# Two expert layers: the next expert's row transposes one block later, and Pool's weight halving behind all five scatters

## The chip, the cores and the metric

The kernel runs on one core of a Trainium2 chip. The metric is device time in microseconds (us) for one launch; the median of three timed runs of the kernel before was 1044.2 us (1043.35 to 1045.22). The profile is one further execution.

## The reference, cut to what matters

The reference is a block of four residual steps on x (16 x 112 tokens of width 256): cross attention over a context of 375 keys, a mixture of experts, a second cross attention, and a second mixture of experts. The two mixtures are the places of the change. Both have 8 experts of hidden width 1024, and every token goes to two of them:

```
# layer 0, per expert e, rows xg gathered by the router (at most 560)
h = gelu(xg @ w1[e] + b1[e]);  y = h @ w2[e] + b2[e];  x[token] += gate * y
# layer 1
h = silu(x @ w1[e]) * (x @ w3[e]);  y = h @ w2[e];     x[token] += w * y
```

All of it is float32. The kernel makes each product from two halves of each operand (an upper half rounded to the PE's reduced format and the remainder), with three matmuls per product.

## The kernel before

The program is written by hand per engine: each engine has its own list of work, in order, and semaphores join them. TensorE is called PE here, VectorE DVE, ScalarE ACT, GpSimd Pool, SyncE SP. The order of the work around the change is fixed by the loops of `pe_experts`, `act_experts`, `dve_experts`, `pool_experts` and `sp_experts`; all run over the experts, and layer 0 and layer 1 use the same loops.

One expert has these stages.

1. Its rows (up to 560, in five pieces c = 0 to 4, the last of 48 rows) are read from a DRAM scratch into XG by SP (L1852). PE transposes them in three groups (`transposes`, L514): pieces 0 and 1, pieces 2 and 3, piece 4. Below they are T0, T2 and T4. ACT copies each group out of PSUM as the upper half XGH (`gathered_hi`, L835) and DVE writes the remainder XGL (`gathered_lo`, L1332). All three belong to the expert that comes next, and are done while PE works on the present one.
2. `hidden` (matmuls at L323): two halves of the columns, eight blocks of 128 hidden units each, so 16 units per expert, numbered gi. In layer 0 a unit is six matmuls, and ACT applies the gelu (L847) into a ring GT of six buffers. In layer 1 a unit has twelve, ACT applies silu (L850) and DVE multiplies (L1342). DVE then writes the upper half HTH of the unit (L1346, a cast); the lower half HTL is written by DVE (L1349) or by Pool (L1602). Pool has the odd units but the first odd one, so seven of 16. ACT may fill a GT buffer again only when the lower half of the unit six before is written.
3. `rows_out` (L323, and L563 where the fifth block is empty): five blocks of output rows, each 24 matmuls from HTH, HTL and the second weight. Block 0 waits for the lower halves of the first eight units, block 2 for those of all 16.
4. Each block leaves PSUM by DVE (`rows_done`, L1359 or L1361), in layer 0 is scaled on ACT (`rows_gated`, L857), and Pool adds it to the result by an indirect DMA (`rows_added`, L1614), a scatter.

Weights come in chunks of 128 x 1024. SP loads one into one of four staging buffers WG (`sp_chunk`, L1717), ACT writes the upper half WH (L716), and the remainder WL is made by DVE (L953), or by Pool for every fourth chunk (L1520). "Pool's halving" is that last instruction. SP may load the chunk after next-but-two into a staging buffer only when the remainder of the chunk in it is made. In the output part of each expert, ACT and the two others treat two chunks in layer 0 and four in layer 1, of which Pool has one.

SP's list for an expert reads: the rows of the expert after next (which waits until the scatters of the expert before have landed), then the chunks, of which the last in layer 0 waits for Pool's halving.

Of the kernel before, what the change touches and what calls it, by code (L numbers as in the profile page):

```python
# [15 lines left out]
E, F = 8, 1024  # L16
# [29 lines left out]
NPT = 8  # L46
NY = 4
NG = 6

CHUNKS0 = ((0, 4), (4, 4), (8, 4), (12, 3), (15, 1))  # L50
CHUNKS1 = ((0, 3), (3, 3), (6, 3), (9, 3), (12, 2), (14, 2))
# [17 lines left out]
def build_kernel(nc, x, ctx_n, ctx_t, mask, bmask, wq, wk, wv, wo, wrt, w1, b1, w2, b2, gw, v1, v2, v3, const, out):  # L69
    top = ExitStack()  # L70
    with top:
# [427 lines left out]
        def pe_experts(e, layer, between=None):  # L499
            base, per, mats = (0, 4, 1) if layer == 0 else (4 * E, 6, 2)  # L500
            XG, XGH, XGL, HTH, HTL, GT = ebufs[layer]

            def transposes(ex, c0):
                u, n = ex % 2, min(2, 5 - c0)
                bk = pe_bank(e, ("g", layer, ex, c0), xgl[layer], 3 * ex + c0 // 2 + 1)
                if ex or c0 == 0:
                    e.wait_ge(d_xg[u], xg_landed(layer, ex))
                else:
                    e.wait_ge(d_xg_first[c0 // 2 - 1], 16 * (layer + 1))
                r = rows_of(c0)  # L510
                for c in range(c0, c0 + n):
                    for k in range(2):
                        o = (c - c0) * r + k * n * r
                        t = e.transpose(ps[:, bk, o:o + r], XG[0:r, u, c, k * 128:(k + 1) * 128], ident[0:r, 0:r])  # L514
                t.then_inc(full(bk), 1)

            def hidden(ex, hf, width):
                cols = slice(hf * HALF, hf * HALF + width)
                for f in range(8):
                    for w in range(mats):  # L520
                        un = ((ex * 2 + hf) * 8 + f) * mats + w
                        bk = un % 4
                        if un >= 4:
                            if layer == 0:
                                e.wait_ge(g_act[0], un - 3)
                            elif w == 0:
                                e.wait_ge(g_act[1], (un - 4) // 2 + 1)
                            else:
                                e.wait_ge(g_mul, (un - 4) // 2 + 1)
                        pairs = []  # L530
                        for k in range(2):
                            c = base + per * ex + 2 * w + k
                            hi, lo = chunk(c)
                            if hf == 0 and f == 0:
                                e.wait_ge(*wl_of(c))
                            pairs.append(((hi[:, f * 128:(f + 1) * 128], lo[:, f * 128:(f + 1) * 128]), (XGH[:, k, cols], XGL[:, k, cols])))
                        three(ps[:, bk, 0:width], pairs, e).then_inc(h_mm[layer], 1)

            def rows_out(ex, c, full):
                n = 5 * ex + c  # L540
                bk = 4 + n % 2
                if n >= 2:
                    e.wait_ge(y_out[layer], n - 1)
                if layer == 1 and ex == E - 1 and c == 0:
                    e.wait_ge(o_y, 1)
                if c == 0:
                    for k in range(2):
                        e.wait_ge(*wl_of(base + per * ex + per - 2 + k))
                if c in (0, 2):
                    n_dve, n_pool = hl_of((ex * 2 + c // 2) * 8 + 7)  # L550
                    e.wait_ge(hl_dve[layer], n_dve)
                    e.wait_ge(hl_pool[layer], n_pool)
                pairs = []
                r = rows_of(c)
                toks = slice(c * RB, c * RB + r)
                for k in range(8):
                    hi, lo = chunk(base + per * ex + per - 2 + k // 4)
                    o = slice((k % 4) * D, (k % 4 + 1) * D)
                    pairs.append(((HTH[:, k, toks], HTL[:, k, toks]), (hi[:, o], lo[:, o])))
                if full:  # L560
                    three(ps[0:r, bk, 0:D], pairs, e).then_inc(y_mm[layer], 1)
                else:
                    e.matmul(ps[0:r, bk, 0:D], pairs[7][0][0], pairs[7][1][0], start=True, stop=True).then_inc(y_mm[layer], 1)  # L563

            for c0 in (0, 2, 4):
                transposes(0, c0)
            for ex in range(E):
                if ex == 0:
                    e.wait_ge(r_fl, layer + 1)
                e.wait_ge(xgl[layer], 3 * ex + 2)  # L570
                hidden(ex, 0, HALF)
                e.wait_ge(xgl[layer], 3 * (ex + 1))
                with e.If(e.value_load(fl[0:1, layer, ex:ex + 1], min_val=0, max_val=1)):
                    hidden(ex, 1, HALF)
                with e.Else():
                    hidden(ex, 1, NARROW - HALF)
                for c in range(4):
                    if ex + 1 < E and c in (0, 2):
                        transposes(ex + 1, c)
                    rows_out(ex, c, True)  # L580
                if ex + 1 < E:
                    transposes(ex + 1, 4)
                with e.If(e.value_load(fl[0:1, layer, ex:ex + 1], min_val=0, max_val=1)):
                    rows_out(ex, 4, True)
                with e.Else():
                    rows_out(ex, 4, False)
                if between and ex == E - 2:
                    between()
# [237 lines left out]
        def act_experts(e, layer, between=None):  # L826
# [39 lines left out]
            for ex in range(E):  # L866
                for hf in range(2):
                    for f in range(8):
                        activated((ex * 2 + hf) * 8 + f)
                        n = side_chunk(layer, ex, hf, f)  # L870
                        if n is not None:
                            act_weights_hi(e, n)
                last = layer == 0 and ex == E - 1
                for c in range(5):
                    if ex + 1 < E and c in (0, 2, 4):
                        gathered_hi(ex + 1, c)
                    if layer == 0:
                        rows_gated(ex, c)
                    n = base + per * ex + 10 + c
                    if c < per - 2 and n < NCHUNK and not last:  # L880
                        act_weights_hi(e, n)
                for c in range(per - 2 if last else 0):
                    act_weights_hi(e, base + per * ex + 10 + c)
                if between and ex == E - 2:
                    between()
# [433 lines left out]
        def dve_experts(e, layer, between=None):  # L1319
# [51 lines left out]
            for ex in range(E):  # L1371
                for hf in range(2):
                    for f in range(8):
                        halves((ex * 2 + hf) * 8 + f)
                        n = side_chunk(layer, ex, hf, f - 2)
                        if n is not None:
                            lo(n)
                last = layer == 0 and ex == E - 1
                for c in range(5):
                    if ex + 1 < E and c in (0, 2, 4):  # L1380
                        gathered_lo(ex + 1, c)
                    rows_done(ex, c)
                    if c < per - 2 and not last:
                        lo(base + per * ex + 10 + c)
                for c in range(per - 2 if last else 0):
                    lo(base + per * ex + 10 + c)
                if between and ex == E - 2:
                    between()
# [201 lines left out]
        def pool_experts(e, layer, between=None):  # L1590
# [3 lines left out]
            def lo(n):  # L1594
                if n % 4 == 3 and n < NCHUNK:
                    pool_weights_lo(e, n)
# [26 lines left out]
            for ex in range(E):  # L1623
                for hf in range(2):
                    for f in range(8):
                        if by_pool((ex * 2 + hf) * 8 + f):
                            halves_lo((ex * 2 + hf) * 8 + f)
                        n = side_chunk(layer, ex, hf, f - 2)
                        if n is not None:
                            lo(n)  # L1630
                last = layer == 0 and ex == E - 1
                for c in range(5):
                    rows_added(ex, c)
                    if c < per - 2 and not last:
                        lo(base + per * ex + 10 + c)
                for c in range(per - 2 if last else 0):
                    lo(base + per * ex + 10 + c)
                if between and ex == E - 2:
                    between()
# [381 lines left out]
```

## Time and profile before

| | before |
|---|---|
| median of three timed runs | 1044.2 us |
| profiled execution, its own time | 1040.72 us |
| its span, first to last instruction | 1038.9 us |
| PE busy | 917.7 us, 88% |
| DVE busy | 686.5 us, 66% |
| ACT busy | 542.8 us, 52% |
| Pool busy | 463.2 us, 45% |
| mean granted TensorE clock | 0.943 |

The profiled execution lies 3.5 us below the median. A busy time is a sum over the whole program, which has four stages with different limits: the first attention to about 383 us, the experts of layer 0 to about 600 us, the second attention to about 715 us, the experts of layer 1 to the end. A DVE or Pool instruction that is held up after it has begun counts as busy in the profile, so that its duration shows the hold.

### The profile page before, as it was taken

How to read it: one execution, taken by the hardware profiler on the slowest of the kernel's cores; microseconds unless marked ns; L12 is line 12 of the kernel's file. 1: busy time of each engine (PE TensorE's matmuls, PEld its weight loads, DVE VectorE, ACT ScalarE, POOL GpSimd, SP SyncE). 2: the span in 40 equal slices, each digit the busy share in tenths (PEclk: the TensorE clock that was granted, in tenths of full speed). 3: DMA queues.
4: the chain of work that ended last, by engine and by line, in shares of the span. 5: the costliest groups of instructions: out<-in, count | busy, mean ns of one | idle time of the engine just before them, and what ended most of it. 6: DMA issues, size and time to landing. Idle time of an engine off the chain costs nothing. (4 is left out here: it accounts for less than half of the span.)

```text
span 1038.9 us, 22775 instructions
## 1 busy us (share of the span) xinstructions
PE 917.7 (88%) x7879; PEld 839.4 (81%) x7879; DVE 686.5 (66%) x1947; ACT 542.8 (52%) x1208; POOL 463.2 (45%) x446
## 2 busy tenths in 40 slices
PE   4889999999999839999999849854999999999997
PEld 4778778878887628999999827644999999999987
DVE  6466676675667647776677648675677788787443
ACT  3578888887888735555565524311333433343220
POOL 2033234242413345767666632564355455545514
PEclk8799999999999959999999969965999999999999
DMA  7878888886776057878867576536254335334101
GB/s 193 167 205 199 202 203 198 253 196 180 192 170 161 30 163 202 206 180 204 210 181 188 120 199 182 180 121 226 81 138 117 94 115 136 100 106 123 22 5 23
DMA packets 110036, 160.22 MB, mean 154 GB/s; under 512 B 11600, under 2 KB 98992, under 8 KB 107984
## 3 DMA queue, kind: packets, MB, share of 16 engines
q1 hardware_dynamic: 95968, 140.16, 49.8%
q0 software_dynamic: 13936, 18.33, 8.9%
q8 instruction: 78, 1.28, 0.5%
q14 instruction: 54, 0.44, 0.1%
HBM read 103.45 MB, written 56.96 MB: 154 GB/s over the span
## 5 line engine op out<-in xcount | busy, mean ns | idle before, releaser
L323 PE MATMUL ps<-XGH,WH 128*128 128x280 f32 (+1 forms) x768 | 220.3, 287 | 3.2 <-DVE GT L1342 2.2
L323 PE MATMUL ps<-XGL,WH 128*128 128x280 f32 (+1 forms) x768 | 221.6, 288 | 0.0
L323 PE MATMUL ps<-XGH,WL 128*128 128x280 f32 (+1 forms) x768 | 221.2, 288 | 0.0
L1218 DVE CUSTOM_DVE_ANT_0 NS<-ps,negm 112x375 f32<-112x375 f32 x256 | 137.9, 545 | 87.9 <-PE ps L429 84.9
L1602 POOL TENSOR_TENSOR HTL<-GT,HTH 128x280 fp32r<-128x280 f32 x112 | 115.5, 1033 | 165.0 <-DVE HTH L1346 165.0
L775 ACT ACTIVATE PP<-NS,MN 112x375 f32<-112x375 f32 x256 | 156.7, 613 | 3.2 <-DVE MN L1218 2.7
L323 PE MATMUL ps<-WH,HTH 128*128 128x256 f32 (+1 forms) x536 | 152.4, 284 | 2.4 <-DVE XG L1359 2.4
L323 PEld LDWEIGHTS ps<-XGH,WH 128*128 128x128 f32 x768 | 147.9, 193 | 4.1 <-DVE GT L1342 2.8
L323 PE MATMUL ps<-WL,HTH 128*128 128x256 f32 (+1 forms) x536 | 150.6, 281 | 0.0
L323 PE MATMUL ps<-WH,HTL 128*128 128x256 f32 (+1 forms) x536 | 150.0, 280 | 0.0
L323 PEld LDWEIGHTS ps<-XGH,WL 128*128 128x128 f32 x768 | 148.0, 193 | 0.0
L323 PEld LDWEIGHTS ps<-XGL,WH 128*128 128x128 f32 x768 | 147.6, 192 | 0.0
L437 PE MATMUL ps<-cst,PP 112*125 112x112 f32 x768 | 134.5, 284 | 12.2 <-ACT PP L775 10.2
L437 PEld LDWEIGHTS ps<-cst,PP 112*125 112x125 f32 x768 | 110.9, 190 | 33.2 <-ACT PP L775 28.3
L781 ACT ACTIVATE PT<-ps 125x336 f32<-125x336 f32 x256 | 115.5, 451 | 16.0 <-PE ps L437 15.5
L1346 DVE CAST HTH<-GT 128x280 fp32r<-128x280 f32 x256 | 108.7, 432 | 17.3 <-ACT GT L847 12.8
L850 ACT ACTIVATE GT<-ps 128x280 f32<-128x280 f32 x128 | 51.8, 404 | 130.7 <-PE ps L323 128.4
L429 PE MATMUL ps<-KST,QST 96*112 96x376 f32 x256 | 104.4, 409 | 1.6 <-DMA KST<-k_scratch 1.6
L323 PEld LDWEIGHTS ps<-WH,HTH 128*128 128x128 f32 (+1 forms) x536 | 99.2, 185 | 3.0 <-DVE XG L1359 2.9
L323 PEld LDWEIGHTS ps<-WL,HTH 128*128 128x128 f32 (+1 forms) x536 | 99.3, 185 | 0.0
L323 PEld LDWEIGHTS ps<-WH,HTL 128*128 128x128 f32 (+1 forms) x536 | 99.3, 185 | 0.0
L1560 POOL TENSOR_TENSOR CL<-CT,CH 128x752 fp32r<-128x752 f32 x14 | 25.1, 1789 | 147.3 <-ACT CH L729 147.3
(211 smaller groups left out, 1879.4 us busy)
## 6 DMA issues: line engine op xcount, KB each, us to landing
WG<-in_v SPq DMA_DIRECT2D x48, 512.0 KB, 3.8
KST<-k_scratch SPq DMA_DIRECT2D x48, 376.0 KB, 5.6
WG<-in_w SPq DMA_DIRECT2D x32, 512.0 KB, 5.0
k_scratch<-KHL SPq DMA_DIRECT2D x64, 188.0 KB
CT<-in_ctx_t SPq DMA_DIRECT2D x32, 375.0 KB, 7.2
xg_scratch<-zero SPq DMA_DIRECT2D x8, 1289.8 KB, 9.7
xg_scratch<-zero SPq DMA_DIRECT2D x16, 586.2 KB, 8.9
XG<-xg_scratch SPq DMA_DIRECT2D x14, 536.0 KB, 3.7
```

The costliest lines, as they stand in the source:

```text
L323: m = e.matmul(out_ap, l, r, start=n == 0, stop=n == len(steps) - 1)
L429: e.matmul(ps[0:S, n % 3, 0:KP], QST[0:ROWS_KQ, b // 2 % 2, up, j, o:o + S], KST[0:ROWS_KQ, b % 2, j, :], start=True, stop=True).then_inc( ...
L437: t = e.transpose(ps[0:KC, 3 + n % 2, c * S:(c + 1) * S], PP[:, n % 4, c * KC:(c + 1) * KC], ident[0:S, 0:S])
L775: e.activation(PP[:, n % 4, :], NS[:, n % 4, :], ACT.Exp, bias=MN[:, n % 4:n % 4 + 1], scale=-1.0).then_inc(exp_done, 1)
L781: e.activation(PT[:, n % NPT, :], ps[0:KC, 3 + n % 2, 0:3 * S], ACT.Copy).then_inc(cp_done, 1)
L850: e.activation(GT[:, gi % NG, :], ps[:, 2 * gi % 4, 0:HALF], ACT.Silu).then_inc(g_act[1], 1)
L1218: e.tensor_tensor_reduce(out=NS[:, n % 4, :], in0=ps[0:S, n % 3, 0:KEYS], in1=negm[:], scale=1.0, scalar=3.0e38, op0=ALU.add, op1=ALU.min, ...
L1346: e.tensor_copy(HTH[:, f, cols], g).then_inc(hh[layer], 1)
L1560: e.tensor_tensor(CL[:], CT[:, b % 2, :, :], CH[:], ALU.subtract).then_inc(cl_done, 1)
L1602: e.tensor_tensor(HTL[:, f, cols], GT[:, gi % NG, :], HTH[:, f, cols], ALU.subtract).then_inc(hl_pool[layer], 1)
```

## The change

`TURNED` maps an output block to the group of transposes that stands ahead of it. T0 stood ahead of block 0 and now stands ahead of block 1; T2 stood ahead of block 2 and now stands ahead of block 3; T4 stays ahead of block 4. The copies on ACT and the remainders on DVE go along. On Pool, the halving of a weight chunk stood between the scatters (behind scatter 1 in layer 0 and for the experts of even number in layer 1, behind scatter 3 for the others) and now stands behind scatter 4.

```
+TURNED = {1: 0, 3: 2, 4: 4}
...
                 for c in range(4):
-                    if ex + 1 < E and c in (0, 2):
-                        transposes(ex + 1, c)
+                    if ex + 1 < E and c in TURNED:
+                        transposes(ex + 1, TURNED[c])
                     rows_out(ex, c, True)
...
-                    if ex + 1 < E and c in (0, 2, 4):
-                        gathered_hi(ex + 1, c)
+                    if ex + 1 < E and c in TURNED:
+                        gathered_hi(ex + 1, TURNED[c])
...
-                    if ex + 1 < E and c in (0, 2, 4):
-                        gathered_lo(ex + 1, c)
+                    if ex + 1 < E and c in TURNED:
+                        gathered_lo(ex + 1, TURNED[c])
...
-                last = layer == 0 and ex == E - 1
                 for c in range(5):
                     rows_added(ex, c)
-                    if c < per - 2 and not last:
-                        lo(base + per * ex + 10 + c)
-                for c in range(per - 2 if last else 0):
+                for c in range(per - 2):
                     lo(base + per * ex + 10 + c)
```

On Pool, two experts of layer 0 before (HTL are lower halves of hidden units, x_scratch the scatters, WL the halving of a chunk; x7 means seven in a row):

```order
L1602 TENSOR_TENSOR HTL<-GT,HTH 128x280 x7
L1614 DMA x_scratch<-XG 1792x256 x2
L1520 TENSOR_TENSOR WL<-WG,WH 128x1024
L1614 DMA x_scratch<-XG 1792x256 x3
L1602 TENSOR_TENSOR HTL<-GT,HTH 128x280 x7
L1614 DMA x_scratch<-XG 1792x256 x2
```

The same place of the changed kernel (its lines are three higher):

```order
L1605 TENSOR_TENSOR HTL<-GT,HTH 128x280 x7
L1617 DMA x_scratch<-XG 1792x256 x5
L1523 TENSOR_TENSOR WL<-WG,WH 128x1024
L1605 TENSOR_TENSOR HTL<-GT,HTH 128x280 x7
L1617 DMA x_scratch<-XG 1792x256 x5
L1523 TENSOR_TENSOR WL<-WG,WH 128x1024
```

The halving has moved from between the scatters to directly ahead of the next expert's lower halves.

On DVE, the output part of one expert of layer 0 before (XGL are the remainders of the next expert's rows, XG the output blocks):

```order
L1346 CAST HTH<-GT 128x280
L1332 TENSOR_TENSOR XGL<-ps,XGH 128x2x256
L1359 TENSOR_TENSOR XG<-ps,B 128x256
L953 TENSOR_TENSOR WL<-WG,WH 128x1024
L1359 TENSOR_TENSOR XG<-ps,B 128x256
L1332 TENSOR_TENSOR XGL<-ps,XGH 128x2x256
L1359 TENSOR_TENSOR XG<-ps,B 128x256 x2
```

And in the changed kernel:

```order
L1349 CAST HTH<-GT 128x280
L1362 TENSOR_TENSOR XG<-ps,B 128x256
L956 TENSOR_TENSOR WL<-WG,WH 128x1024
L1335 TENSOR_TENSOR XGL<-ps,XGH 128x2x256
L1362 TENSOR_TENSOR XG<-ps,B 128x256 x2
L1335 TENSOR_TENSOR XGL<-ps,XGH 128x2x256
L1362 TENSOR_TENSOR XG<-ps,B 128x256
```

Each remainder has moved behind one output block, as the transposes have on PE.

## Rows read from the trace of the kernel before

**Rows 1.** Busy us of each engine (instructions), PEclk, DMA, by stretch.

```profile
383.00:600.00 217.00, 202.59 (x1647) 199.20 (x1647) 150.03 (x292) 119.03 (x227) 142.14 (x105) 0.97 0.74 189
715.00:1039.00 324.00, 311.09 (x2480) 303.38 (x2480) 213.55 (x427) 104.99 (x198) 148.75 (x110) 0.98 0.37 99
```

**Rows 2.** Waits of PE in layer 0: total us, times, longest.

```profile
PE ps L514 <- DMA XG<-xg_scratch: 14.1, 5, 10.3
PE ps L323 <- DVE XG L1359: 2.4, 1, 2.4
```

**Rows 3.** Waits of PE in layer 1, the same columns.

```profile
PE ps L323 <- DVE GT L1342: 2.2, 3, 1.3
```

**Rows 4.** Timeline of PE, layer 0: T2 of experts 1 to 6, two waits.

```profile
409.86 0.37 PE L323 MATMUL ps<-WH,HTH 128*128 128x256 f32 x1 [2.43 <-DVE XG L1359]
...
435.06 0.60 PE L514 MATMUL ps<-cst,XG 128*128 128x128 f32 x4
...
459.29 0.60 PE L514 MATMUL ps<-cst,XG 128*128 128x128 f32 x4
...
479.16 0.63 PE L514 MATMUL ps<-cst,XG 128*128 128x128 f32 x4 [1.58 <-DMA XG<-xg_scratch]
...
485.29 0.60 PE L514 MATMUL ps<-cst,XG 128*128 128x128 f32 x4
...
510.73 0.60 PE L514 MATMUL ps<-cst,XG 128*128 128x128 f32 x4
...
535.51 0.60 PE L514 MATMUL ps<-cst,XG 128*128 128x128 f32 x4
...
560.58 0.60 PE L514 MATMUL ps<-cst,XG 128*128 128x128 f32 x4
```

**Rows 5.** Timeline of Pool: last lower half of experts 1 to 6.

```profile
432.65 0.79 POOL L1602 TENSOR_TENSOR HTL<-GT,HTH 128x280 fp32r<-128x280 f32 x1 [0.94 <-DVE HTH L1346]
...
458.37 0.79 POOL L1602 TENSOR_TENSOR HTL<-GT,HTH 128x280 fp32r<-128x280 f32 x1 [0.94 <-DVE HTH L1346]
...
482.11 0.79 POOL L1602 TENSOR_TENSOR HTL<-GT,HTH 128x280 fp32r<-128x280 f32 x1 [0.94 <-DVE HTH L1346]
...
508.05 0.79 POOL L1602 TENSOR_TENSOR HTL<-GT,HTH 128x280 fp32r<-128x280 f32 x1 [0.94 <-DVE HTH L1346]
...
534.05 0.80 POOL L1602 TENSOR_TENSOR HTL<-GT,HTH 128x280 fp32r<-128x280 f32 x1 [0.95 <-DVE HTH L1346]
...
559.50 0.79 POOL L1602 TENSOR_TENSOR HTL<-GT,HTH 128x280 fp32r<-128x280 f32 x1 [0.95 <-DVE HTH L1346]
```

**Rows 6.** Busy us by engine while expert 3 is in its hidden part.

```profile
471.00:482.00 11.00, 9.42 (x83) 9.26 (x82) 10.76 (x21) 6.44 (x13) 7.46 (x8) 1.00 0.58 141
```

**Rows 7.** Timeline of Pool, end of expert 2.

```profile
464.62 2.98 POOL L1520 TENSOR_TENSOR WL<-WG,WH 128x1024 fp32r<-128x1024 f32 x1
...
471.51 1.54 POOL L1614 DMA_INDIRECT x_scratch<-XG  x1 [0.30 <-issue]
```

**Rows 8.** Timeline of DVE: instructions beside a halving of Pool, and alone.

```profile
465.58 0.42 DVE L1359 TENSOR_TENSOR XG<-ps,B 128x256 f32<-128x256 f32 x1 [0.24 <-PE ps L323]
...
743.73 1.22 DVE L953 TENSOR_TENSOR WL<-WG,WH 128x1024 fp32r<-128x1024 f32 x1
...
755.79 2.74 DVE L953 TENSOR_TENSOR WL<-WG,WH 128x1024 fp32r<-128x1024 f32 x1
...
763.49 0.31 DVE L1346 CAST HTH<-GT 128x280 fp32r<-128x280 f32 x1
...
799.30 2.81 DVE L1346 CAST HTH<-GT 128x280 fp32r<-128x280 f32 x1
```

**Rows 9.** Timeline of Pool, layer 1: the halvings beside those.

```profile
754.47 2.98 POOL L1520 TENSOR_TENSOR WL<-WG,WH 128x1024 fp32r<-128x1024 f32 x1
...
798.98 2.97 POOL L1520 TENSOR_TENSOR WL<-WG,WH 128x1024 fp32r<-128x1024 f32 x1
```

**Rows 10.** SP's queue at the end of expert 2: reads of rows for expert 4.

```profile
475.10 0.93 SPq L1852 DMA_DIRECT2D XG<-xg_scratch  x2
```

## The prediction, made before the changed kernel had run

> **What bounds the kernel now.** I began with the busy times by stretch. In the experts of layer 0 PE is busy for 202.6 of 217 us, in those of layer 1 for 311 of 324, at a granted clock of 0.97 and 0.98 [rows 1]. PE is the limit, and only the moments in which it stands can be won or added to. The waits of PE name them. In layer 0 it waits 14.1 us for gathered rows, 10.3 of it once, ahead of expert 0, which the change does not touch; the other four, 3.8 us, stand ahead of T0 in later experts, and the longest is 1.58. A further 2.4 is for DVE's output block in expert 0 [rows 2, 4]. In layer 1 it waits three times for DVE's product, 2.2 us in all and 1.3 at most [rows 3].
>
> Then I looked for what comes close behind PE. In the timelines of layer 0, Pool's last lower half of an expert ends at 433.44, 459.16, 482.90, 508.84, 534.85 and 560.29 [rows 5], and the T2 that now stands ahead of block 2 starts at 435.06, 459.29, 485.29, 510.73, 535.51 and 560.58 [rows 4]. Block 2 needs that lower half. The margins are 1.62, 0.13, 2.39, 1.89, 0.66 and 0.29 us: DVE and Pool together run just ahead of PE. They have no slack of their own: in 11 us of the hidden part of expert 3 DVE shows 10.76 busy, against 7.46 of Pool [rows 6]. A good part of DVE's time there is being held up by Pool, as the next rows show.
>
> **What a halving on Pool costs DVE.** A DVE remainder of a weight chunk takes 1.22 us alone. One that began at 755.79, while Pool's halving ran from 754.47 to 757.45, took 2.74: it ended 1.1 after the halving, so it got nothing done before. A cast takes 0.31 alone and took 2.81 beside the halving of 798.98 to 801.95, and ended 0.16 after it [rows 8, 9]. An output block, which DVE reads from PSUM, took its 0.42 at 465.58, inside the halving of 464.62 to 467.60 [rows 7, 8]. So between the output blocks, where the halving stands now, it holds up little, and among casts and remainders it stops DVE for as long as it lasts. The Trainium skill says this as a rule (page "SBUF — State Buffer", section "Who interferes with whom"): the second ports of DVE are shared with GpSimd and locked for a whole instruction, for casts and for instructions with two SBUF inputs, while one with a single SBUF input outside the two-port modes goes free. The three rows agree. Taken at its word, a halving of 2.98 would stop DVE for up to 2.98, and the sum below would be 4.7 larger than with the 2.2 taken from rows.
>
> **The change, part by part.** No instruction is added or removed.
>
> *Pool's halving in layer 0.* The five scatters no longer have it between them; the last now begins at 471.51 and ends at 473.05 [rows 7], and comes up to 1.9 us earlier. Behind it stands the halving and behind that the next expert's lower halves. DVE is then in casts and remainders without a pause. Its loss d lies between 1.5 (2.74 less 1.22: the instruction that began 1.3 us into a halving) and 2.98 (all of the halving). A cast that met one at its start lost 2.5; DVE will be inside an instruction of 0.3 or so when Pool begins, so I take d = 2.2. Queued behind the stopped instruction are DVE's remaining halves and one weight remainder, and for DVE wait Pool (which needs its casts), ACT (by the ring of six) and PE at blocks 0 and 2. As the two engines have no pause later in the hidden part, all of d is still there at the last lower half.
>
> *T0 and T2 a block later.* T0 now has 2.9 us more ((485.29 - 479.16 - 0.4) / 2 for one block): the four waits of 3.8 in all go away. Block 2 now comes where T2 started, and T2 behind it. So per expert the program moves by (end of the last lower half + d) less (start of T2): with d = 2.2 that is 0.58, 2.07, -0.19, 0.31, 1.54 and 1.91 for experts 1 to 6, in sum 6.2 us later. The gain of the waits is in these numbers already, since the starts of T2 contain them. In expert 0 no moved halving is ahead, block 2 still waits until 409.86 for DVE, and T2, which used to lie inside that wait, now comes after: 0.4 (estimate, from its 0.60 for four overlapping transposes). Expert 7 has no transposes left to move; I put it at 0.8, between nothing and the 1.7 that expert 6 would have without T2's share. Layer 0: 6.2 + 0.4 + 0.8 = 7.4 us later.
>
> *ACT and DVE* do the copies of T0 and T2 a block later. T2 is followed by block 3, T4 and block 4, over 3 us, and its copy and remainder are short beside that (nothing).
>
> *SP.* In layer 0 its last chunk of an expert waits for the halving, and behind it stand the reads of rows, now at 475.10 [rows 10]. These wait for the scatters, which land up to 1.9 us earlier; the halving would end near 474. So the reads go out at the same time as now, and T0 asks for them 2.9 later (nothing; the price if not is rival 2).
>
> *Layer 1.* PE needs DVE's product, with four PSUM banks of room. For odd experts the halving stands ahead of the last scatter already and costs the 2.2 us of waits; it moves one scatter back. For even experts it moves from between the output blocks (754.47) to the same place. Each of six boundaries (the seventh has the overflow block behind it) then costs between nothing and 1.3; the mean of the three is 0.73. A scatter later, DVE is one or two units further on, with PE's banks no emptier, so I take 0.5 each: 3.0 less the 2.2 of now, 0.8 later, with bounds of -2.2 and +5.6.
>
> The sum is 7.4 + 0.8 = 8.2 us. On the profiled execution that is 1040.7 + 8.2 = 1048.9, and on the median of the timed runs, which lies 3.5 higher, 1052.4.
>
> **The rivals.**
>
> 1. *The halving is absorbed and the waits are won: faster.* If DVE makes up for the halving before block 2, T0's 3.8 and layer 1's 2.2 go and 0.4 comes: 1038.6. The layer-0 terms balance at d near 1.0. For it: the margins of experts 1, 3 and 4 are 1.6 to 2.4. Against: 0.13 to 0.66 for the other three, and 10.76 busy of 11.
>
> 2. *The rows come late as well.* A chunk of 512 KB now goes out right ahead of the reads of rows. At the 189 GB/s of the stretch it takes 2.8 us, so the rows would land near 481.5 in expert 3, where T0 would ask at 477.58 + 2.9 = 480.5. Most of that hides in the wait for the lower halves; with half a us left in each of six experts it is 3 more: 1055.4.
>
> 3. *Pool sets the pace, not DVE.* Pool's lower halves start when scatters and halving are done. It is free at 473.05 now; with the scatters 1.9 earlier and 2.98 of halving behind them it would be free about 1 later. With 0.8 in place of 2.2 as d, the six terms are -2.2, and with 0.4, 0.3 for expert 7 and 0.8 for layer 1 the sum is -0.7: 1043.5, no change. Against: in rows 6 it is DVE that has no idle time.
>
> **How the numbers follow.** Forecast 1052.4, chance 0.63; its own range is 1045 to 1059. Rival 1 has 0.14, rival 2 0.08, rival 3 0.15. With d = 1.5 and -2.2 in layer 1 the sum is 2.0 + 0.4 - 2.2 = 0.2 (1044.4); with d = 2.98, 1.7 for expert 7 and 5.6 it is 10.9 + 0.4 + 1.7 + 5.6 = 18.6 (1062.8). The range 1042 to 1060 leaves out rival 1 and the far end of the upper bound. About 0.2%, 2.1 us, is what a measurement of this kernel can tell from no change. Faster by more than that: rival 1 and a little of rival 3, 0.16. Within: most of rival 3 and the low end of the forecast, 0.14. Slower: 0.70.
>
> **What would show it.** In the profile of the changed kernel, PE's waits for gathered rows in layer 0 should fall to the first 10.3; new waits of 1 to 2 us should stand at blocks 0 or 2, for HTL of Pool or DVE, in experts 2, 5 and 6 above all; a DVE cast or remainder of 2 to 3 us should stand at the start of each hidden part, beside L1523. In layer 1 the waits for the product should be up to six. If those long DVE instructions are there and PE does not wait behind them, rival 1 is right and I have overrated how full DVE is. If T0 still waits for rows, it is rival 2.

## The result, and the profile after

| kernel | median us | lowest to highest | runs | ratio to before (95% interval) |
|---|---|---|---|---|
| before, on the same chip | 1045.34 | 1041.27 to 1048.12 | 10 | 1 |
| changed | 1057.92 | 1052.68 to 1060.88 | 9 | 1.0117 (1.0094 to 1.014) |

The changed kernel is slower by 12.6 us where 8.2 were forecast. The time lies inside the range of 1042 to 1060. The profiled execution took 1060.07 us (span 1058.2, granted clock 0.946), 2.2 above its median, while the one of before lay 4.6 under the median of this measurement. So the two profiles are 19.3 us apart, more than the medians, and a part of that is not the change: by the starts of the hidden parts (PE's first matmul of each, at L323 before and L326 after) 3.5 us are lost ahead of the first expert, where nothing was edited.

Busy time by stretch in the changed kernel (columns as in [rows 1]; the third stretch is the hidden part of expert 3, beside [rows 6]):

```profile
383.00:610.00 227.00, 206.66 (x1647) 200.40 (x1647) 171.66 (x293) 117.27 (x227) 140.31 (x104) 0.97 0.69 179
730.00:1058.00 328.00, 313.20 (x2480) 304.40 (x2480) 218.47 (x427) 105.93 (x198) 147.98 (x110) 0.98 0.36 97
478.00:489.00 11.00, 10.01 (x85) 9.67 (x84) 10.79 (x20) 5.74 (x12) 6.70 (x6) 1.00 0.53 165
```

DVE, the third of the busy times, has the same work in layer 0 as before and shows 171.7 us of it, held instructions included, in place of 150.0. PE, the first, rises by 4 with the same number of matmuls. The granted clock is that of before.

Waits of PE in layer 0 and in layer 1 of the changed kernel (engine, line, what was waited for: us in total, times, longest), which answer to [rows 2] and [rows 3]:

```profile
PE ps L517 <- DMA XG<-xg_scratch: 10.4, 1, 10.4
PE ps L326 <- POOL HTL L1605: 7.8, 13, 2.9
PE ps L326 <- issue: 2.8, 2, 2.0
PE ps L326 <- ACT GT L850: 2.8, 4, 0.7
PE ps L517 <- DVE XGL L1335: 0.2, 1, 0.2
```

```profile
PE ps L326 <- DVE GT L1345: 4.8, 6, 1.1
```

The four waits of T0 for rows are gone; only the first 10.4 are left. In their place stand thirteen waits for Pool's lower halves, four for ACT's GT (L850), and in layer 1 six for the product in place of three. The cause is in the timelines of Pool and DVE at the end of expert 2 (start, duration, instruction, idle time ahead of it and what ended it):

```profile
476.05 1.37 POOL L1617 DMA_INDIRECT x_scratch<-XG  x1 [0.30 <-issue]
476.97 2.86 POOL L1523 TENSOR_TENSOR WL<-WG,WH 128x1024 fp32r<-128x1024 f32 x1
480.79 0.79 POOL L1605 TENSOR_TENSOR HTL<-GT,HTH 128x280 fp32r<-128x280 f32 x1 [0.96 <-DVE HTH L1349]
```

```profile
475.85 0.30 DVE L1349 CAST HTH<-GT 128x280 fp32r<-128x280 f32 x1
476.18 0.45 DVE L1352 TENSOR_TENSOR HTL<-GT,HTH 128x280 fp32r<-128x280 f32 x1
476.55 3.46 DVE L1349 CAST HTH<-GT 128x280 fp32r<-128x280 f32 x1
480.04 0.45 DVE L1352 TENSOR_TENSOR HTL<-GT,HTH 128x280 fp32r<-128x280 f32 x1
```

The cast of 0.30 us takes 3.46 when the halving stands beside it and ends 0.18 after the halving. Pool's next lower half waits for that very cast (0.96 us of idle time, "DVE HTH L1349"). What it costs PE is seen in the timeline of PE one expert earlier (expert 2), with Pool's last lower half ahead of it in a fence of its own:

```profile
465.13 0.79 POOL L1605 TENSOR_TENSOR HTL<-GT,HTH 128x280 fp32r<-128x280 f32 x1 [0.94 <-DVE HTH L1349]
```

```profile
458.04 0.38 PE L326 MATMUL ps<-XGH,WH 128*128 128x232 f32 x1 [0.70 <-ACT GT L850]
459.25 0.36 PE L326 MATMUL ps<-WH,HTH 128*128 128x256 f32 x1 [0.28 <-POOL HTL L1605]
...
466.07 0.35 PE L326 MATMUL ps<-WH,HTH 128*128 128x256 f32 x1 [0.50 <-POOL HTL L1605]
466.26 0.28 PE L326 MATMUL ps<-WL,HTH 128*128 128x256 f32 x1
466.38 0.28 PE L326 MATMUL ps<-WH,HTL 128*128 128x256 f32 x1
```

PE stops late in the hidden part (458.04, no PSUM bank drained yet), at block 0 (459.25) and at block 2 (466.07). Block 2 begins 0.15 us after the lower half that it needs has ended at 465.92. Then 0.19 us pass between its first two matmuls against 0.12 between later ones.

Experts 1 to 5 of layer 0 now all take 26.5 us from hidden part to hidden part (26.57, 26.51, 26.54, 26.52, 26.69), where before they took 24.2 to 26.0. That evenness is the mark of another limit: DVE and Pool set the pace, and PE, the limit before, waits for them a little in several places.

### The profile page after: what moved, and what is told of

It is laid out like the page before. It is cut to its first block and busy times, and to the rows that moved or that the text cites. A ratio compares the mean times of both kernels' runs of the same rounds, so it can differ in the third digit from the quotient of the medians.

```text
span 1058.2 us, 22775 instructions
## 1 busy us (share of the span) xinstructions
PE 924.7 (87%) x7879; PEld 841.2 (79%) x7879; DVE 710.8 (67%) x1947; ACT 542.6 (51%) x1208; POOL 465.0 (44%) x446
## 5 line engine op out<-in xcount | busy, mean ns | idle before, releaser
L326 PE MATMUL ps<-XGH,WH 128*128 128x280 f32 (+1 forms) x768 | 221.7, 289 | 11.1 <-DVE GT L1345 4.8
L326 PE MATMUL ps<-XGL,WH 128*128 128x280 f32 (+1 forms) x768 | 221.5, 288 | 0.0
L326 PE MATMUL ps<-XGH,WL 128*128 128x280 f32 (+1 forms) x768 | 221.3, 288 | 0.2 <-issue 0.2
L326 PE MATMUL ps<-WH,HTH 128*128 128x256 f32 (+1 forms) x536 | 153.6, 286 | 7.8 <-POOL HTL L1605 7.8
L326 PEld LDWEIGHTS ps<-XGH,WH 128*128 128x128 f32 x768 | 147.9, 193 | 14.3 <-DVE GT L1345 6.2
L326 PE MATMUL ps<-WL,HTH 128*128 128x256 f32 (+1 forms) x536 | 150.5, 281 | 0.0
L326 PE MATMUL ps<-WH,HTL 128*128 128x256 f32 (+1 forms) x536 | 150.1, 280 | 0.0
L326 PEld LDWEIGHTS ps<-XGH,WL 128*128 128x128 f32 x768 | 148.0, 193 | 0.4 <-issue 0.4
L326 PEld LDWEIGHTS ps<-XGL,WH 128*128 128x128 f32 x768 | 147.7, 192 | 0.0
L1349 DVE CAST HTH<-GT 128x280 fp32r<-128x280 f32 x256 | 133.5, 531 | 14.6 <-ACT GT L850 10.2
L326 PEld LDWEIGHTS ps<-WH,HTH 128*128 128x128 f32 (+1 forms) x536 | 99.1, 185 | 10.2 <-DVE XG L1362 7.5
L326 PEld LDWEIGHTS ps<-WL,HTH 128*128 128x128 f32 (+1 forms) x536 | 99.4, 185 | 0.0
L326 PEld LDWEIGHTS ps<-WH,HTL 128*128 128x128 f32 (+1 forms) x536 | 99.3, 185 | 0.0
```

Of the source, the lines that this page charges most:

```text
L326: m = e.matmul(out_ap, l, r, start=n == 0, stop=n == len(steps) - 1)
L1349: e.tensor_copy(HTH[:, f, cols], g).then_inc(hh[layer], 1)
```

## The experiments

Theory A: a halving on Pool that stands where DVE works from SBUF holds DVE up for its length, and neither engine has slack. Theory B: the loss comes from the transposes (T2 behind block 2, the copies behind an output block), and the halving is absorbed. Theory C (rival 3): it is Pool's longer list, not DVE's stop. Every edit below is made to the changed kernel; ratios are to the kernel before on the same chip. The first four share 29 runs of it (median 1044.67), the last four another 29 (1046.0).

| kernel | median us | runs | ratio (95% interval) |
|---|---|---|---|
| Pool's move alone | 1060.72 | 6 | 1.0156 (1.0115 to 1.0196) |
| late transposes alone | 1044.93 | 12 | 1.0003 (0.9978 to 1.0027) |
| Pool's move in layer 1 only | 1048.57 | 12 | 1.0037 (1.0013 to 1.0061) |
| all halvings on DVE | 1042.4 | 12 | 0.9969 (0.9948 to 0.9991) |
| the same, transposes as before | 1045.03 | 12 | 0.999 (0.9966 to 1.0015) |
| the same, T0 late alone | 1042.09 | 11 | 0.997 (0.9952 to 0.9988) |
| moved halvings cut to a quarter | 1042.69 | 12 | 0.9969 (0.9951 to 0.9987) |
| moved halvings made twice | 1091.47 | 5 | 1.0452 (1.0426 to 1.0479) |

**Each part alone.** The first kernel keeps Pool's move and puts the transposes back:

```
-TURNED = {1: 0, 3: 2, 4: 4}
+TURNED = {0: 0, 2: 2, 4: 4}
```

> Only the halvings stand behind the five scatters; the transposes are where they were before. Theory A (Pool's halving stops DVE's casts at the start of the hidden part, and DVE and Pool have no slack there): as slow as the changed kernel, 1055 to 1061 us against 1045.3 before, with PE waiting for lower halves at blocks 0 and 2 of layer 0 and six waits for DVE's product in layer 1. Theory B (the later transposes cost the time, since T2 leaves the cover of a wait and the next expert's rows come later): the time of before, 1044 to 1047.

The second keeps the late transposes and puts Pool's loop back:

```
+                last = layer == 0 and ex == E - 1
                 for c in range(5):
                     rows_added(ex, c)
-                for c in range(per - 2):
+                    if c < per - 2 and not last:
+                        lo(base + per * ex + 10 + c)
+                for c in range(per - 2 if last else 0):
                     lo(base + per * ex + 10 + c)
```

> Only the transposes, copies and remainders are a block later; Pool's halvings are where they were before. Theory A: 1041 to 1045 us: the four waits for gathered rows (3.8) go, 0.4 comes in expert 0, and where the last lower half sets the pace a little of it is given back; layer 1 keeps its three waits of 2.2. Theory B: 1054 to 1059.

Pool's move alone gives the whole loss (1.0156), the transposes alone give nothing (1.0003). Theory B falls. With Pool's move alone PE waits eight times for ACT's GT, and only twice, 1.2 us in all, for the lower halves that were expected at blocks 0 and 2. T0's waits for rows are there again:

```profile
PE ps L517 <- DMA XG<-xg_scratch: 16.9, 7, 10.4
PE ps L326 <- ACT GT L850: 5.4, 8, 1.1
```

With the transposes alone, waits of PE in layer 0 and three of those for lower halves in its timeline:

```profile
PE ps L517 <- DMA XG<-xg_scratch: 11.4, 2, 10.3
PE ps L326 <- POOL HTL L1605: 4.0, 4, 2.9
```

```profile
464.31 0.36 PE L326 MATMUL ps<-WH,HTH 128*128 128x256 f32 x1 [0.36 <-POOL HTL L1605]
...
489.33 0.36 PE L326 MATMUL ps<-WH,HTH 128*128 128x256 f32 x1 [0.46 <-POOL HTL L1605]
...
539.68 0.36 PE L326 MATMUL ps<-WH,HTH 128*128 128x256 f32 x1 [0.33 <-POOL HTL L1605]
```

This is where the 3.8 us of T0's waits [rows 2] go without any halving in the way: 1.1 stays as a wait for rows, and 1.15 comes back ahead of block 2, which now asks for the lower halves a T2 earlier, with some 0.25 of slower start behind each of the three. What is left is under 1 us, and layer 1 takes it back: PE waits there twice for the remainder XGL, 0.46 each (at 836.51 and 910.40), which it did not before, and from its second hidden part to its eighth that layer takes 237.4 us where before took 235.8.

**One layer alone.** Pool's move in layer 1, Pool's old loop in layer 0, late transposes in both:

```
+                late = layer == 1 or ex == E - 1
                 for c in range(5):
                     rows_added(ex, c)
-                for c in range(per - 2):
+                    if c < per - 2 and not late:
+                        lo(base + per * ex + 10 + c)
+                for c in range(per - 2 if late else 0):
                     lo(base + per * ex + 10 + c)
```

> The changed kernel, with the halvings put back between the scatters in layer 0 alone. Theory A: layer 0 as with the transposes alone (about 3 us under before), layer 1 as in the changed kernel (3 to 5 over before): 1044 to 1049 us. The stretch of layer 1 is 5 us longer than before in its profile, that of layer 0 no longer than before. Theory B: 1054 to 1059.

Against before this is 0.0037, 3.9 us (1.4 to 6.4), and against the late transposes alone 0.0034, 3.6 us. The profile puts it in layer 1: from the second hidden part to the eighth it takes 239.9 us against 235.8 before, 4.1 more where 5 was expected, while layer 0, from its first hidden part to its last output block, takes 205.8 against 205.9. The changed kernel, in a measurement of its own, has 0.008 more than this one, 8.4 us: the part of layer 0. The ratios are each uncertain by about 0.0024, and so their differences by more. The six waits are the same as in the changed kernel:

```profile
PE ps L326 <- DVE GT L1345: 4.9, 6, 1.1
```

**The halving's length.** If DVE is held for as long as the halving lasts, the loss must follow its size. In one kernel the moved halvings take only 256 of the 1024 columns (it leaves out the other remainders), in another each is made twice:

```
-            e.tensor_tensor(WL[n % NR][:], WG[:, n % NSTG, :], WH[n % NR][:], ALU.subtract).then_inc(wl_pool, 1)
+            e.tensor_tensor(WL[n % NR][:, 0:width], WG[:, n % NSTG, 0:width], WH[n % NR][:, 0:width], ALU.subtract).then_inc(wl_pool, 1)
...
-                    lo(base + per * ex + 10 + c)
+                    lo(base + per * ex + 10 + c, 256)
```

> The changed kernel, with the moved halvings of Pool cut to the first 256 of 1024 columns; three quarters of these remainders are left out. Theory A: DVE is stopped for 0.6 to 0.8 us in place of 2.2 to 2.7, so layer 0 comes out near what the late transposes alone gave and layer 1 loses its six waits for the product: 1041 to 1047 us. If the place in the list costs the time whatever the length (SP's chunk and reads queued behind it, Pool starting its lower halves late): 1053 to 1059.

```
             e.wait_ge(wh_done, n + 1)
+            if twice:
+                e.tensor_tensor(WL[n % NR][:], WG[:, n % NSTG, :], WH[n % NR][:], ALU.subtract).then_inc(tw, 1)
+                Chain.tw += 1
+                e.wait_ge(tw, Chain.tw)
```

> The changed kernel, with each moved halving of Pool made twice, one after the other. Theory A: DVE is stopped for some 5 us in place of 2.6 at 13 boundaries. In layer 0 all of the further 2.5 comes through in seven experts (17 us), in layer 1 at six boundaries up to 2.5 each (10 to 15): 1078 to 1092 us. If only the place costs: 1057 to 1062.

0.9969 for a quarter, 1.0117 for one, 1.0452 for two. The loss rises with the length, and with a quarter of a halving it is gone, although DVE is held for longer there than was expected: the cast below loses 1.5 us (1.80 less 0.30), not 0.6 to 0.8. Pool and DVE at the end of expert 2, with a quarter:

```profile
472.36 1.37 POOL L1617 DMA_INDIRECT x_scratch<-XG  x1 [0.30 <-issue]
473.29 1.21 POOL L1523 TENSOR_TENSOR WL<-WG,WH 128x256 fp32r<-128x256 f32 x1
```

```profile
472.87 1.80 DVE L1349 CAST HTH<-GT 128x280 fp32r<-128x280 f32 x1
474.70 0.45 DVE L1352 TENSOR_TENSOR HTL<-GT,HTH 128x280 fp32r<-128x280 f32 x1
```

and with two:

```profile
483.46 2.88 POOL L1525 TENSOR_TENSOR WL<-WG,WH 128x1024 fp32r<-128x1024 f32 x1
486.42 2.38 POOL L1528 TENSOR_TENSOR WL<-WG,WH 128x1024 fp32r<-128x1024 f32 x1
```

```profile
483.05 3.46 DVE L1350 CAST HTH<-GT 128x280 fp32r<-128x280 f32 x1
486.55 2.56 DVE L1353 TENSOR_TENSOR HTL<-GT,HTH 128x280 fp32r<-128x280 f32 x1
489.02 0.51 DVE L1350 CAST HTH<-GT 128x280 fp32r<-128x280 f32 x2
```

Each halving shown holds exactly one DVE instruction, and the held one ends 0.2 to 0.3 us after it; the second halving holds the remainder of 0.45 for 2.56. In layer 1 of the kernel with two, PE waits seven times for the product:

```profile
PE ps L327 <- DVE GT L1346: 16.3, 7, 2.9
```

With a quarter there is no such wait in layer 1. The Trainium skill's rule (page "SBUF — State Buffer", section "Who interferes with whom"), that GpSimd and DVE lock the shared ports for a whole instruction and the other one blocks instead of going slower, agrees with these rows: one held instruction per halving, for all of it. The recorded starts are another matter: the held cast of 476.55 begins 0.42 ahead of its halving (see the last section).

**Without Pool.** All halvings go to DVE, each between output blocks as DVE's others are:

```
-            return (wl_pool, n // 4 + 1) if n % 4 == 3 else (wl_dve, n // 4 * 3 + n % 4 + 1)
+            return wl_dve, n + 1
...
-                if n % 4 != 3 and n < NCHUNK:
+                if n < NCHUNK:
                     dve_weights_lo(e, n)
...
-                if n % 4 == 3 and n < NCHUNK:
+                if n < 0:
                     pool_weights_lo(e, n)
```

> The changed kernel, with DVE making the halvings that Pool had (17 of 128 x 1024, at its place of the loop between output blocks). Theory A: no instruction of Pool is left that stops DVE for 2 to 3 us, and DVE has time between the output blocks: the waits for gathered rows and for DVE's product go, 1036 to 1042 us, under both kernels. Theory B: 1054 to 1059. A third theory (Pool's list, not DVE, sets the pace, since its lower halves start later behind the halving) also expects a time under before here, but in the changed kernel's profile DVE would not show casts of 3 us and no idle time.

The time, 1042.4, lies just above the 1036 to 1042 expected. DVE gets 1.22 us more for each chunk and is still better off. The casts by the costliest groups of before, of the changed kernel and of this one (busy us, mean ns of one | idle time ahead):

```profile
L1346 DVE CAST HTH<-GT 128x280 fp32r<-128x280 f32 x256 | 108.7, 432 | 17.3 <-ACT GT L847 12.8
```

```profile
L1349 DVE CAST HTH<-GT 128x280 fp32r<-128x280 f32 x256 | 133.5, 531 | 14.6 <-ACT GT L850 10.2
```

```profile
L1349 DVE CAST HTH<-GT 128x280 fp32r<-128x280 f32 x256 | 91.0, 363 | 18.1 <-ACT GT L850 13.7
```

The 256 casts take 24.8 us more in the changed kernel than before, and 17.7 less than before without Pool's halvings. PE's waits for rows and for the product go as the changed kernel was to make them go; a new one of about half a us stands at five hidden parts, for the remainder of T2's rows:

```profile
PE ps L326 <- DVE XGL L1335: 2.6, 5, 0.6
```

The same kernel was run with the two other orders of transposes, to see what these are worth once the halvings are out of the way:

```
-TURNED = {1: 0, 3: 2, 4: 4}
+TURNED = {0: 0, 2: 2, 4: 4}
```

> DVE makes all halvings, and the transposes are where they were before. Asked: what the later transposes are worth once no halving of Pool is in the way. With DVE making all and the transposes late, PE waited five times 0.5 us for the remainders of T2 at the start of a hidden part of layer 0. Theory A: those go; the waits for gathered rows are smaller than the 3.8 of before, since the scatters are no longer split by a halving and the reads of rows go out earlier: 1038 to 1043 us, within 3 of the kernel with late transposes (1042.4). If the late transposes gave the gain of that kernel: 1044 to 1047.

```
-TURNED = {1: 0, 3: 2, 4: 4}
+TURNED = {1: 0, 2: 2, 4: 4}
```

> DVE makes all halvings, T0 is a block later, T2 where it was before. Theory A: neither the waits for gathered rows nor those for T2's remainders are left in layer 0: 1037 to 1041 us, the lowest of all. If T2's place does not matter: 1042 as with both late.

The first missed its expectation: with the transposes as before it is no faster than before (0.999), and T0 waits for rows again, three times in the later experts of layer 0:

```profile
429.87 0.63 PE L517 MATMUL ps<-cst,XG 128*128 128x128 f32 x4 [0.35 <-DMA XG<-xg_scratch]
482.01 0.63 PE L517 MATMUL ps<-cst,XG 128*128 128x128 f32 x4 [1.58 <-DMA XG<-xg_scratch]
509.23 1.09 PE L517 MATMUL ps<-cst,XG 128*128 128x128 f32 x4 [2.82 <-DMA XG<-xg_scratch]
```

So freeing DVE wins nothing by itself that these runs can tell (0.9966 to 1.0015): where the lower halves are early, T0's rows are what PE waits for. With T0 late alone it is 0.997, as with both late, and not the 1037 to 1041 us expected: no effect of T2's place can be told. The five waits for T2's remainder are gone in its profile, and five for DVE's output block stand there instead (L566, 1.6 us in all). Whether late T0 is what makes the 0.2% between 0.999 and 0.997 stays open, as the intervals overlap. The kernels with all halvings on DVE and T0 late are the ones that beat both kernels, by 0.3% against before and 1.5% against the change.

## Why the prediction was right

**The hold: right, at nearly the size.** From the start of a hidden part to the end of Pool's last lower half, experts 1 to 6 took 17.09, 17.49, 17.02, 16.94, 17.54 and 18.19 us before and take 19.69, 19.66, 19.67, 19.65, 19.81 and 19.68 now: d is 2.60, 2.17, 2.65, 2.71, 2.27 and 1.49, 2.3 in the mean where 2.2 was taken. The held cast itself loses 3.2 (3.46 less 0.30), more than d: what makes up the rest (the halving between the output blocks costs nothing any more, and DVE had 0.24 of 11 us idle in [rows 6]) was not measured apart. So it is in part luck that d came out near 2.2: the estimate took the hold too small, 2.5 from one cast where the moved halvings cost 3.2, and made no allowance for what DVE makes up. The larger price of 2.98 would have put the sum at 12.9, beside the measured 12.6, but by a d that was not there.

**Layer 0: right in mechanism, a term was left out.** Experts 1 to 6 took 1.23, 2.31, 0.52, 1.11, 1.90 and 1.45 us more from block 4 to block 4, 8.5 in all where 6.2 were predicted. Put the measured d into the prediction's own formula and it gives 0.98, 2.04, 0.26, 0.82, 1.61 and 1.20, 6.9 in all. What is missing is 0.25 to 0.29 in each of the six. The formula let block 2 run at full pace from the moment in which the last lower half ends; in the rows above it starts 0.15 later, and its first matmuls are slower by some 0.1. With 2.07 for expert 7 (0.8 predicted) and -0.16 for expert 0 (0.4 predicted) layer 0 is 10.4 longer in the two profiles. By the runs it is 8.4 of the 12.6.

**T0's waits: they went, and were worth nothing.** The prediction had them inside the formula and did not count them as a gain, which was right: the transposes alone showed why, since the next wait, block 2's for the lower halves, stands right behind. The sum 7.4 did not rest on them.

**The waits' places: partly wrong.** I expected single waits of 1 to 2 us in experts 2, 5 and 6 above all. They are 0.2 to 0.9 us each, up to three in an expert, in experts 1 to 7 but expert 4, which has none; in four of them one is for ACT's GT late in the hidden part. The margins of [rows 4, 5] were right as a sum, but once the pace is DVE's the loss of each expert is set by its former period (24.2 to 26.0, now 26.5), not met at one place.

**Layer 1: the term that was mis-sized.** I took 0.5 us for each of six boundaries, 3.0 less the 2.2 of now. The six waits are 0.77, 0.70, 0.79, 1.06, 0.80 and 0.71, 4.8 in all:

```profile
782.80 0.40 PE L326 MATMUL ps<-XGH,WH 128*128 128x280 f32 x1 [0.77 <-DVE GT L1345]
...
895.14 0.40 PE L326 MATMUL ps<-XGH,WH 128*128 128x280 f32 x1 [1.06 <-DVE GT L1345]
```

Each costs about 0.25 us more than the idle time shown: the matmul of 782.80 starts 1.06 behind the one ahead of it and the next follows after 0.23, where 0.13 each is usual, so that 1.03 is lost and 0.77 recorded. That makes 6.3 against 2.9 of before by the same reckoning: 3.4. Measured from the second hidden part to the eighth it is 4.0 in the profiles, and 3.6 to 3.9 by the runs, not 0.8. The mean of the three waits of before, 0.73, which stood beside it, would have been the better price.

The step that failed is the size of the hold. In all nine waits, three before and six now, PE waits for what the held DVE instruction loses, less 2.07 or 2.08 us. Before, the cast of 799.30 [rows 8] lost 2.51, and the wait behind it was 0.43; a longer one, which the prediction's rows do not have, lost 3.37, and the wait was 1.29:

```profile
871.56 3.67 DVE L1346 CAST HTH<-GT 128x280 fp32r<-128x280 f32 x1
```

```profile
876.13 0.40 PE L323 MATMUL ps<-XGH,WH 128*128 128x280 f32 x1 [1.29 <-DVE GT L1342]
```

Now the six held instructions lose 2.8 to 3.1. At the first boundary it is 3.14 less 0.30, and 2.84 less 2.07 is the wait of 0.77:

```profile
778.27 0.45 DVE L1345 TENSOR_TENSOR GT<-ps,GT 128x280 f32<-128x280 f32 x1 [1.14 <-PE ps L326]
778.76 3.14 DVE L1349 CAST HTH<-GT 128x280 fp32r<-128x280 f32 x1
781.93 0.45 DVE L1352 TENSOR_TENSOR HTL<-GT,HTH 128x280 fp32r<-128x280 f32 x1
782.30 0.44 DVE L1345 TENSOR_TENSOR GT<-ps,GT 128x280 f32<-128x280 f32 x1
```

The product of 782.30 frees the bank for which PE starts at 782.80. So the room is the same wherever the halving stands, as the prediction had it (PE's banks no emptier), but 0.5 a boundary stands for a loss of 2.6. The same subtraction fits the other lengths: with a quarter of a halving DVE loses 1.1 to 1.5 and PE never waits; with two, at the first boundary, 2.85 and 2.07 are lost and the wait is 2.85.

**The rivals.** Rival 1 (absorbed) is out: it needs d near 1.0; with a quarter of the halving the kernel did come out faster, 0.9969. Rival 2 (rows late) is out: T0 never waits for rows after expert 0, although SP's reads do go out behind the chunk, at 480.40, 7.6 us into the expert against 9.2 before [rows 10]. Rival 3 (Pool's list) is out by the traces, not by a run of its own: every edit that changed Pool's list changed the hold of DVE too. In layer 0 each of Pool's 49 lower halves in experts 1 to 7 had to wait for DVE's cast (0.96 us idle above), DVE shows 10.79 of 11 us, and a held DVE instruction stands beside each halving shown; in layer 1 PE waits for DVE's product, which does not pass through Pool.

## What to carry to other kernels

A Pool instruction with two SBUF inputs belongs where DVE reads PSUM or idles. Where DVE works from SBUF, the halvings here held one DVE instruction for all of their length (it then lasts 0.2 to 0.7 us longer than the halving's record); what that costs the kernel is the loss less the room that the limiting engine has (2.08 us in layer 1 here). Before a wait of the limiting engine is counted as a gain, look at the next thing that engine asks for and at the margin there; the 3.8 us of waits here were worth less than 1. When the forecast moves a wait, add the restart behind it: here about 0.25 us each time, some 3 us for the six waits at block 2 and the six in layer 1.

## What was not expected

The hold has a part that does not depend on the halving's size. The cast loses 3.2 us beside a whole halving and 1.5 (1.80 less 0.30) beside a quarter, so 1024 columns cost about 2.2 and something near 0.9 is fixed (worked out from these two). The held cast starts at 476.55, ahead of the recorded start of the halving at 476.97, while the last scatter still shows (476.05 to 477.42). Two halvings in a row show the same: 2.88 for the one behind a scatter, 2.38 for the one behind a halving. The scatter by itself does not hold DVE: in the kernel with all halvings on DVE, the same cast of expert 2 beside the same scatter takes its usual time,

```profile
471.18 1.37 POOL L1617 DMA_INDIRECT x_scratch<-XG  x1 [0.30 <-issue]
```

```profile
471.69 0.30 DVE L1349 CAST HTH<-GT 128x280 fp32r<-128x280 f32 x1
```

and so do the others that its timeline lists singly wholly inside a scatter, with no other Pool instruction near (26 in all, 0.29 to 0.39). What is steady is the end: wherever a moved halving held DVE in the changed kernel, it ends 2.41 to 2.44 after the record of the scatter ahead of it, and a quarter 0.76 to 0.78 after; the second halving of a pair, with no scatter ahead, takes 2.38 above. So the length proper of a halving counts from the end of the scatter, and the hold begins before that, here 0.87 before (476.55 to 477.42) and ahead of the recorded start of the halving too. That is the fixed part. Why the hold begins so early is not shown.

In some executions PE stands once for 2 us in the hidden part of an expert without anything that the profile shows:

```profile
507.69 0.37 PE L326 MATMUL ps<-XGH,WH 128*128 128x232 f32 x1 [2.03 <-issue]
```

In the changed kernel it cost nothing, as that expert too took 26.5 us: PE was the engine with slack there. With a quarter of a halving a like one (2.08 at 502.41) made its expert 28.2 us long where its neighbours took 24.8 to 24.9; the granted clock was 0.78 in the 7.6 us behind it, where the changed kernel kept 1.00.
